# A sandwich block on 8 cores: the softmax tail reordered, and ScalarE's order in the last phase

## The diff under test

In step 16 the first two `raw_load`s stand ahead of `gather(15)` in SyncE's queue; the first unit is sorted and turned around `softmax_a(14)` rather than behind it; the last unit's softmax moves one step later; and the gate chunks move to earlier steps. In the last phase `p_turn` is split into its transposes and its eviction. `d_tr`, which issues eight transposes and two ScalarE copies, stands between the two halves of the out projection and ahead of `d_fo`; the first half's eviction stands behind `d_fo`, and the second half's behind the square root in `d_ln`.

```diff
--- before.py
+++ after.py
@@ -655,14 +655,21 @@
 
     def p_turn(U, hh, b, eng):
 
+        p_turn_pe(U, hh, b)
+        p_turn_ev(U, hh, b, eng)
+
+    def p_turn_pe(U, hh, b):
         hd, o = PHB[ph_of(U)]
         for h in range(8):
             tp = op("tensor", lambda e, h=h: e.transpose(
                 bass.AP(ph, b * 1024 + h * 128, [[8192, WK], [1, 128]]),
                 sv(hd, o + (hh * 8 + h) * WK, [1, WK]), idb[:]), pcp[U, hh], bank[b], done=(h == 7))
         phfree[ph_of(U), hh] = tp
+
+    def p_turn_ev(U, hh, b, eng):
         bank[b] = ptt[U, hh] = evict(eng, PT[U % 2][0:WK, hh * 1024:(hh + 1) * 1024],
-                                     bass.AP(ph, b * 1024, [[8192, WK], [1, 1024]]), tp, ptfree[U % 2])
+                                     bass.AP(ph, b * 1024, [[8192, WK], [1, 1024]]),
+                                     phfree[ph_of(U), hh], ptfree[U % 2])
 
     def pv_unit(U, b):
 
@@ -809,39 +816,42 @@
                 wgt[s // 2 - 2] = w_part(rw2, "wg", s // 2 - 2, *y01free)
         elif s == 16:
             v_next(len(vwork))
+            prfree = [(lastqk,)] * 5
+            for u in range(2):
+                raw_load(u, scat[u])
             gather(15)
-            prfree = [(lastqk,)] * 5
             vbfree[0:4] = [(lastqk,)] * 3 + [(lastqk, zl[0])]
             thfree[0] = thfree[1] = qsfree[5]
             ptfree[0], ptfree[1] = vst[0], rsfree[0]
-            for u in range(5):
+            for u in range(2, 5):
                 raw_load(u, scat[u])
             softmax_b(13)
             scatter(13)
             for u in range(4):
                 v_load(u)
-            g_next(3)
+            class_sort(0)
+            g_next(5)
             softmax_a(14)
+            op("scalar", None, vst[0], vst[1], rsfree[0], rsfree[1], done=False)
+            class_turn(0)
+            class_sort(1)
             g_next(2)
             softmax_e(14)
-            class_sort(0)
-            op("scalar", None, vst[0], vst[1], rsfree[0], rsfree[1], done=False)
-            class_turn(0)
             softmax_b(14)
             scatter(14)
-            class_sort(1)
-            g_next(3)
-            softmax_a(15)
+            g_next(1)
         else:
             w = s - 17
             U = {12: 16, 13: 17, 15: 18}.get(w, w + 5 if w < 11 else None)
             if U is not None:
                 raw_load(U, *((scat[U],) if U < NU else (scat[v] for v in range(NU))))
-            g_next(2 - w % 2)
+            g_next((2, 2, 4, 3, 2)[w] if w < 5 else 1)
             class_turn(w + 1)
             class_sort(w + 2)
             class_pv(w)
             if w == 0:
+                softmax_a(15)
+            if w == 1:
                 softmax_e(15)
                 softmax_b(15)
                 scatter(15)
@@ -919,13 +929,14 @@
         opb[tt, half], opm[tt] = proj(GA[tt % 2], wo_, obr, half, gat[tt], wol, between=between)
         oph[tt, half] = opm[tt]
 
-    def d_ln(tt):
+    def d_ln(tt, mid):
 
         X = XS[tt % 4]
         src = [ps[:, opb[tt, h] * 512:(opb[tt, h] + 1) * 512] for h in range(2)]
         Xh = [X[:, h * 512:(h + 1) * 512] for h in range(2)]
         a = stats(src[0], src[1], 0, oph[tt, 0], second=oph[tt, 1])
         q = op("scalar", lambda e: e.activation(sc(14), sc(13), AF.Sqrt, bias=epsc), a)
+        mid()
         r = op("vector", lambda e: e.reciprocal(sc(14), sc(14)), q)
         c1 = sc(80 + tt % 4)
         for h in range(2):
@@ -1002,7 +1013,7 @@
         if s + 3 < NQ:
             raw_load(NU + s + 3)
         if s + 1 < NQ:
-            p_turn(NU + s + 1, 0, 4, "scalar")
+            p_turn_pe(NU + s + 1, 0, 4)
         if s + 2 < NQ:
             p_sort(NU + s + 2, 0, "gpsimd")
         if old is not None:
@@ -1015,20 +1026,28 @@
             d_fin2(old)
         if s < NQ:
             d_gate(s)
+        if pj is not None:
+            d_op(pj, 0)
+        if tr is not None:
+            d_tr(tr)
         if old is not None:
             d_fo(old)
+        if s + 1 < NQ:
+            p_turn_ev(NU + s + 1, 0, 4, "scalar")
         if pj is not None:
-            d_op(pj, 0)
-            d_op(pj, 1, None if tr is None else lambda: d_tr(tr))
-        elif tr is not None:
-            d_tr(tr)
+            d_op(pj, 1)
         if s + 1 < NQ:
-            p_turn(NU + s + 1, 1, 4, "scalar")
+            p_turn_pe(NU + s + 1, 1, 4)
         if s + 2 < NQ:
             p_sort(NU + s + 2, 1, "gpsimd")
+
+        def second():
+            if s + 1 < NQ:
+                p_turn_ev(NU + s + 1, 1, 4, "scalar")
         if pj is not None:
-            d_ln(pj)
-        g_next(3)
+            d_ln(pj, second)
+        else:
+            second()
         if tr is not None:
             d_ffn(tr)
         if old is not None:
```

## The computation

```
y = layernorm(x)                                  # x: (2, 8192, 1024), 16 heads of 64
q, k, v = split(y @ qkv_w.T + qkv_b)
for i, o in enumerate(OFFSETS):                   # 0..32, 48, 64, 96, ... 1536: 44 offsets
    logits[i] = (q . shift(k, o)) / 8 * (1 + q @ scale_embed[i]) + pos_bias[i]   # NEG where pos < o
p = softmax(logits)                               # over the 44 offsets
attn = sum_i p[i] * shift(v, o_i) * if_gain
a = (attn * sigmoid(y @ gate_w.T + gate_b)) @ out_w.T + out_b
x1 = x + layernorm(a)
f = layernorm(x1) @ W.T + bias                    # W: 1024 x 1024, unfolded from G1, G2
out = x1 + layernorm(f)
```

## Baseline

| What | Before |
|---|---|
| time, median (us) | 680.38 |
| the profiled execution (us) | 680.21 |
| its span (us) | 678.7 |
| TensorE matmul, busy | 598.3 us (88%) |
| VectorE, busy | 407.9 us (60%) |
| ScalarE, busy | 337.2 us (50%) |
| GpSimd, busy | 281.8 us (42%) |
| share of the ending chain: PE, VectorE, issue, ScalarE, DMA, SyncE's queue | 62%, 11%, 9%, 7%, 5%, 4% |

### Profiler output for the unedited kernel

The page is one execution under the profiler, slowest core; times in us unless marked ns, Lnnn a source line. Parts: engine busy times, 40 slices in busy tenths (PEclk is TensorE's granted clock), DMA queues, the critical chain, the costliest instruction groups (busy, mean ns, idle before and its releaser), DMA issues.

```text
span 678.7 us, 15345 instructions; the slowest of 8 cores (665.9 to 678.7 us)
## 1 busy us (share of the span) xinstructions
PE 598.3 (88%) x5440; PEld 313.3 (46%) x5440; DVE 407.9 (60%) x774; ACT 337.2 (50%) x492; POOL 281.8 (42%) x283
## 2 busy tenths in 40 slices
PE   1899999999989999999996895997799998989863
PEld 1444455444434555555553563655354454545421
DVE  5455557303225157778886894864577767676752
ACT  3466676433332465555553463465345455555441
POOL 3088888700100142333323476554354545453210
PEclk9999999999998999999999899897899999999987
DMA  8957799799695569999876979969625555563322
GB/s 226 245 148 199 192 322 322 236 246 266 130 175 146 155 182 218 220 218 222 197 184 139 220 158 244 248 170 255 162 62 144 173 158 169 151 173 96 105 51 63
DMA packets 76331, 125.34 MB, mean 185 GB/s; under 512 B 33644, under 2 KB 37164, under 8 KB 75616
## 3 DMA queue, kind: packets, MB, share of 16 engines
q1 hardware_dynamic: 54000, 68.37, 38.7%
q0 software_dynamic: 8096, 25.99, 20.2%
q10 hardware_dynamic: 14160, 30.00, 12.6%
HBM read 84.21 MB, written 52.69 MB: 202 GB/s over the span
## 4 chain that ended last, share of the span: by engine, by line
PE 62%; DVE 11%; issue 9%; ACT 7%; DMA 5%; SPq 4%; DVEq 0%; POOL 0%; ACTq 0%
PE ps L319 26%; PE ps L348 15%; PE ps L913 6%; PE ps L487 5%; SPq L62 4%; PE ps L505 2%; DVE rq L932 2%; DVE stt L263 2%; DMA simg<-rs 2%; PE ps L293 2%; ACT rw L950 2%; DVE stt L264 2%; PE ps L660 2%; DMA rk<-pcimg 2%; PE ps L396 1%
## 5 line engine op out<-in xcount | busy, mean ns | idle before, releaser
L319 PE MATMUL ps<-ry,rw 128*128 128x512 f16 x832 | 189.4, 381 | 1.9 <-DVE stt L280 1.9
L319 PEld LDWEIGHTS ps<-ry,rw 128*128 128x128 f16 x832 | 78.5, 98 | 91.8 <-issue 4.2
L377 POOL COPY rk<-rk 128x896 f16<-128x896 f16 x28 | 50.4, 1803 | 79.7 <-PE ps L660 71.1
L377 DVE CAST rs<-ps 128x896 f16<-128x896 f32 x32 | 34.8, 1091 | 78.4 <-PE ps L396 71.8
L348 PE MATMUL ps<-rw,ry 128*128 128x512 f16 x320 | 76.0, 380 | 0.0
L913 PE MATMUL ps<-rq,rw 128*128 128x512 f16 x256 | 65.4, 391 | 0.0
L725 POOL TENSOR_SCALAR ry<-rx,cst 128x512 f16<-128x512 f32 x32 | 45.7, 1430 | 46.9 <-ACT rx L720 46.4
L913 PE MATMUL ps<-rw 128*128 128x512 f16 x256 | 63.4, 392 | 0.0
L353 ACT CAST rv<-ps 128x512 f16<-128x512 f32 x56 | 32.9, 587 | 55.8 <-PE ps L348 49.2
L328 ACT ACTIVATE rk<-ps,cst 128x512 f16<-128x512 f32 x56 | 38.1, 681 | 29.8 <-PE ps L319 29.7
L660 PE MATMUL ps<-idb,rk 128*112 128x128 f16 x384 | 30.9, 231 | 22.6 <-DVE rk L377 15.2
(11 more groups left out here) (128 smaller groups left out, 1042.8 us busy)
## 6 DMA issues: line engine op xcount, KB each, us to landing
rk<-vimg SPq DMA_DIRECT2D x48, 224.0 KB, 3.5
rx<-xs SPq DMA_DIRECT2D x18, 512.0 KB, 6.6
rq<-xs SPq DMA_DIRECT2D x64, 128.0 KB, 2.9
out<-rq SPq DMA_DIRECT2D x64, 128.0 KB, 2.4
plimg<-zt ACTq DMA_DIRECT2D x7, 1024.0 KB, 11.7
simg<-rs SPq DMA_DIRECT2D x32, 224.0 KB, 3.6
pcimg<-zt ACTq DMA_DIRECT2D x7, 1024.0 KB, 7.6
vimg<-rv ACTq DMA_DIRECT2D x28, 256.0 KB, 4.5
```

The costliest lines, as they stand in the source:

```text
L319: mm = op("tensor", lambda e, ic=ic, wof=wof: e.matmul(ps[:, b * 512:(b + 1) * 512], w[:, wof:wof + 128], yt[:, yo + ic * 512:yo + (ic + 1 ...
L377: return op(eng, lambda e: e.tensor_copy(dst, src), *waits)
```

## Expected

The prediction saw TensorE waiting for sorted units in the softmax tail and for transposed-tile copies in the last phase; 680.4 - 6 + 5 - 4 = 675.4 us, given as 676 us, range 667 to 684.

## On the chip

Change in run time: +0.86%.

The changed kernel takes 686.66 us (median) where the kernel before takes 680.41 us: ratio 1.0086, 95% interval 1.0067 to 1.0106. It is slower by 6 us; 676 us had been forecast.

What follows compares the result with a forecast made beforehand.

Steps and rivals of the forecast that it cites:

- The last phase's turns: Last phase: a wait of about 1.7 us at bank 4 replaces 1.3 us ahead of the FFN; 12 full turns, +5 us.
- The end of the pipeline: Last three turns, without evictions: copies no longer stand behind the two activations, 1.5 us saved each, -4 us.
- The softmax tail: Softmax tail: TensorE's two waits for sorted units shrink, by some 5 us and 1 us, -6 us together.
- the two waits for sorted units: Softmax tail: TensorE, out of gate chunks, waits 8.3 and 6.9 us; some 5 us and 1 us expected to go.
- The forecast's own way to a slower time: Bank 4 wait grows to 2.5 us, +14 us over 12 turns; saturated transfers return first gain; ends near 690 us.
- the first gain: Softmax tail: the saving forecast from the waits for sorted units, which saturated transfers might give back.
- the new wait at the shared bank: Last phase, bank 4: second half's transposes wait for the first half's eviction, about 1.7 us, at worst 2.5 us.

## Looking back

### Why the prediction was wrong

The main cause of the slower time is the turn of the last phase, which grew from 11.47 to 12.07 us in nearly every full turn. The second half's transposes write the PSUM bank that the first half's eviction must empty, and this eviction now stands in ScalarE's queue behind the two copies of the transposed tile and the two activations. TensorE waits 1.6 us for it in each full turn, where it waited 1.0 to 1.4 us ahead of the FFN before. Moving only the second half to another bank, with ScalarE's order untouched, took the wait away and brought the turn to 11.23 us, below the 11.47 of before; from the end of the V projection on (V's end, below), the kernel then took 312.1 us in place of the changed kernel's 321.3 and the 316.6 of before. The last phase's part of the change, alone in the kernel, was slower than the kernel before by 0.72% (0.30 to 1.14%), on a chip where most cores of both had a lower clock; the whole change was slower by 0.86%.

Point by point:

- **The last phase's turns, forecast +5 us: right in mechanism, a little small.** The forecast named the shared bank and a new wait of 1.7 us in place of 1.3; the trace shows 1.6 us at that place. 12 turns took 145.4 us in place of 138.8, +6.6 us. The forecast averaged the old wait over 15 waits, the longer ones of the last turns among them (up to 3.8 us); in the full turns it was 1.05 us in the mean, and not 1.3.
- **The end of the pipeline, forecast -4 us: right in size.** The forecast was that in the last three turns the copies no longer stand behind the two activations. From the product of the fifteenth turn to the end the kernel takes 52.6 us in place of 55.9, in which one more longer turn of +0.6 us is contained. The waits ahead of the FFN there, 1.4, 2.0 and 3.8 us before, are down to one of 0.8, but 1.5 and 3.4 us now stand ahead of the transposes of the normed tile; no run took this stretch apart.
- **The softmax tail, forecast -6 us: wrong, and this is the step that failed.** The forecast took the two waits for sorted units, found 5 us to save in the first and 1 us in the second, and put both into the sum. Locally it came out: the first transposes of a unit stood 11.0 us after V's end in place of 16.7, and the first wait for a sorted unit fell from 8.3 to 3.0 us. The error was to carry a wait saved at the head of the stretch through to its end. TensorE did its gate chunks ahead in that time, and the rows on which the later steps hang landed hardly earlier after V's end: the sort that the second long wait is for started 63.2 us after it in place of 64.3 (means over 8 cores). On the slowest core of each kernel the chain into these rows comes from the last unit's softmax, whose scatter stands ahead of their loads in SyncE's queue; the change moved that softmax a step later, and it ended 39.0 us after V's end in place of 35.0 (means again). The product with V of the last phase's first turn was won by 4.9 us, and then the transposes ahead of the second turn's waited 7.2 us for rows that took 10.4 us to land. At the third turn's product nothing was left: 123.2 us after V's end, in place of 121.8. A part of that belongs to the last phase, since on six of the eight cores the third product waits 3.4 us for an eviction behind the square root; but with the old last phase it came no earlier either (123.7 and 122.3 us in two runs).

The forecast's own way to a slower time was half right: it had the saturated transfers give the first gain back, which fits the rows that landed late, and the new wait at the shared bank grow to 2.5 us, which didn't come.

What holds the third product there is shown in part. Loading the FFN's 2 MB of weights earlier took away the 7.2 us, but the first turn's product came 6.7 us later; with the gate chunks put back in their old steps it was much the same; in both the third product came no earlier (0.8 and 1.6 us later, the second on four cores). Without these 2 MB it came 3.6 us earlier on four cores and 2.4 on all eight, with overlapping ranges. So these moves of TensorE's work and of the weights didn't bring the end of the stretch forward, and it is likely, but not shown, that its transfers have a share in it. Whether the order of SyncE's queue, through which the chains run, or the neighbouring core's transfers hold the rest stays open; neither was tried.

That the weights, which go through GpSimd's queue, delay rows from SyncE's fits the Trainium skill (Trainium Kernel Development and Optimization, section Key Constraints): transfers issued from SyncE's, ScalarE's and GpSimd's queues all run on the same 16 DMA engines and interleave. The trace agrees: with the weights loaded earlier, the 7.2 us were gone, though SyncE's order was the same.

The sum would have been 680.4 + 1.4 + 6.6 - 3.3 = 685.1 us with the measured terms, against 686.66; 1.0 us of the rest lies ahead of V's end, where nothing was changed. The forecast had the right parts of the last phase, and counted on a gain in the tail that the next stretch swallowed.

### What to carry to other kernels

When an eviction is moved back in an in-order queue, look for who writes that buffer next: here a ScalarE copy of 1 us put behind 2.4 us of other work cost 0.6 us in each turn, and one more bank undid it. A wait saved at the head of a stretch counts only if whatever ends the stretch comes earlier too; so read the landing of the last load in it, not only the wait that goes. Do this for each row of the chain behind the saved wait before it goes into the sum.

### What the runs showed of the hardware

On two other chips the profiled kernels with the old tail held a lower granted clock from the first long wait of the tail into the last phase, on six or all eight cores. The profiled kernels with the new tail, on the same chips, were at full clock on all cores at 400 to 420 us. This holds for the profiled runs only: of the executions of the new tail with the old last phase one in four had cores at a mean clock below 0.95, and of those with the second half in another bank four of five; of the kernel before it was all of them. On the chip of the first profiles the kernel before fell to 0.78 to 0.84 in the first long wait too (360 to 380 us, all cores), and was at 0.96 to 1.00 in the next 20 us. With the old tail and the new last phase, stretches of core 1 of one run (us, busy time of PE, PEld, DVE, ACT, POOL, then the granted clock, DMA share, GB/s):

```profile
380.00:400.00 20.00, 20.00 (x208) 11.62 (x206) 17.42 (x22) 11.13 (x15) 13.96 (x12) 0.83 0.77 159
...
500.00:520.00 20.00, 18.80 (x154) 9.40 (x153) 13.79 (x33) 9.06 (x14) 8.64 (x5) 0.81 0.23 62
...
560.00:580.00 20.00, 16.76 (x136) 8.76 (x135) 14.66 (x31) 10.89 (x17) 8.59 (x5) 1.00 0.54 146
```

The same run on core 7, which kept its clock:

```profile
380.00:400.00 20.00, 19.74 (x292) 12.90 (x291) 18.78 (x21) 13.11 (x17) 15.04 (x15) 1.00 0.71 180
...
500.00:520.00 20.00, 16.75 (x135) 8.74 (x134) 14.19 (x32) 11.83 (x19) 7.93 (x5) 1.00 0.56 146
```

Core 1 was granted 0.83 and 0.81 in the first two of these stretches, between its levels of 1.2 and 2.4 GHz, and its turns there took 13.7 us in place of 12.07; core 7 was at full clock in the same two. Cores 4 and 5 stood at 0.81 too from 500 to 520 us, while 6 and 7, on the same die, were at 1.00. Cores 1 and 7 both waited for sorted units in the tail, core 1 by up to 6.5 and core 7 by up to 7.3 us, so the wait alone doesn't say which core loses the clock. The new tail with the old last phase was 1.5% faster than the kernel before on one of these chips, where the kernel before took 691 us in place of 680. The clocks of the cores in each execution bear out that this is the clock: in the kernel before, cores with a mean clock of 0.95 or more had a median span of 673.2 us there, the others 686.2; with the new tail all cores stayed above 0.95 in three of four executions, with a median span of 676.0 us. So there the gain is the clock's, and not that of the saved waits. Why the new tail keeps the clock more often isn't shown.

Neighbouring cores also parted in the changed kernel, one of each two: cores 1, 2, 4 and 6 ended at 683.2 to 683.3 us, cores 0, 3, 5 and 7 at 671.9 to 676.2. From V's end to the first product core 1 took 104.4 us and core 0 98.0. In the kernel before, the two of a pair ended 4.7 to 7.9 us apart. What parts them isn't shown.
